# A decoder layer on one core: ScalarE copies both banks of the transposed probabilities for the second pair of every round, VectorE none of them

## The chip, the cores and the metric

The kernel runs on one core of a Trainium2 chip. The metric is device time in microseconds, from one launch of the program. The engines are TensorE (PE in the profile, its weight loads PEld), VectorE (DVE), ScalarE (ACT), GpSimd (POOL) and SyncE, which issues the transfers (SP). Each engine runs its own instructions in program order and waits on semaphores that the others raise.

## The reference, cut to what matters

A post-norm decoder layer over a batch of 8 elements, 256 tokens of 256 features each: causal self-attention with 16 heads and one shared set of keys and values, then cross-attention with 16 heads and a weight `g` computed from the distances between boxes, then a decision-tree feed-forward. The lines that the change bears on:

```python
sim = jnp.einsum('bhid,bjd->bhij', q, k) * SCALE
attn = jax.nn.softmax(sim, axis=-1)
out = jnp.einsum('bhij,bjd->bhid', attn, v)
...
a = jnp.einsum('bhqd,bhkd->bhqk', q, k) / jnp.sqrt(jnp.float32(D_K))
mn = jax.nn.softmax(jnp.log(jnp.clip(g, 1e-06, None)) + a, axis=-1)
out = jnp.einsum('bhqk,bhkd->bqhd', mn, v).reshape(b, nq, H * D_V)
```

## The kernel before

The program sets up, then runs `body(b, last)` once for each of the 8 batch elements, then the feed-forward. Every engine has its own written-out list of instructions; nothing is scheduled automatically, so the order on an engine is the order of the code.

Heads are handled in pairs. An element has 16 pairs: 0 to 7 are self-attention, 8 to 15 (called `CH + p`) cross-attention. Each attention runs in five rounds `r`: round `r` makes the scores of pairs 2r and 2r+1 and finishes pairs 2r-2 and 2r-1. Here the even pair is the first of a round, the odd pair the second. One pair goes through these steps:

1. TensorE writes the scores into four banks of PSUM, `psS` (`scores1`, L444, and `masks1`, L451; `scores2`, L648). VectorE takes row maxima (L926, L927; L1038).
2. ScalarE takes exponentials into `ee` (L1378; L1426). In cross-attention VectorE then multiplies by `g` and sums (`products2`, L1048, four instructions for a pair).
3. VectorE takes the reciprocal of the sums (`rec`, L959, L1052), and GpSimd scales `ee` by it (L1598, two instructions for a pair).
4. TensorE transposes the probabilities, 128 by 128 at a time, into `psT` (`transposes`, L507). `psT` has two banks, one for each head of the pair. It is not doubled, so the transposes of the next pair wait until both banks have been copied.
5. The two banks are copied into `pt` in SBUF by `take_probs`: bank 0 by ScalarE (L1343, raises `s_pta`), bank 1 by VectorE (L947, raises `s_ptv`). A bank's copy has 384 columns in self-attention, where the causal half leaves one block out, and 512 in cross-attention.
6. TensorE multiplies `pt` with the values into `psO` (`values`, L533, eight matmuls for a pair). The values of both pairs of a round follow each other, behind the second transposes. Then `take_out` brings them to `o_t`: VectorE in self-attention (L963), ScalarE in cross-attention (L1432).

Other work is threaded between these steps: TensorE's projections (L370, L542, L549), ScalarE's copies of the next element's queries (L1334, L1335), sines of the distances (L1347) with a table load ahead, VectorE's scaling of distances (L865, L872, L873). Between the two attentions stands the relational stage, in which TensorE makes `g` in 16 pieces (L466, L477) and VectorE floors each (`relational`, L953) together with the layer norm. The scores of the first cross-attention pair wait for the pieces that lie in their banks.

Of the kernel before, what the change touches and what calls it, by code (L numbers as in the profile page):

```python
# [17 lines left out]
ACT = mybir.ActivationFunctionType  # L18
# [38 lines left out]
NPAIR = 2 * CH  # L57


def decoder(nc, a):  # L60

    with ExitStack() as ctx:
        def sb(name, shape, dt=F32):
            return ctx.enter_context(nc.sbuf_tensor(name, shape, dt))

        def sem(name):
            return ctx.enter_context(nc.semaphore(name))
# [79 lines left out]
        pt = sb("pt", [P, 2, 2, 512])  # L147
# [30 lines left out]
        psT = ctx.enter_context(nc.psum_tensor("psT", [P, 2, 512], F32))  # L178
# [22 lines left out]
        s_pta, s_ptv, s_pv = sem("s_pta"), sem("s_ptv"), sem("s_pv")  # L201
# [36 lines left out]
        def taken(b, u):  # L238

            return through(b, u, RING[u])  # L240
# [12 lines left out]
        def bank_of_values(p):  # L253
            return psO[:, 1, (p % 2) * S:(p % 2 + 1) * S]
# [3 lines left out]
            return 4 * (c % 4) + 2 * (c // 4)  # L258

        ROUNDS = CH // 2 + 1  # L260
        PARTS = 4


# [90 lines left out]
        def _(pe):  # L354
# [76 lines left out]
            def scores1(b, p):  # L431

                if p == 0:
                    pe.wait_ge(s_ring_v, taken(b - 1, SS))
                    pe.wait_ge(s_ring_a, taken(b - 1, KT))
                if p == 1:
                    pe.wait_ge(s_ring_v, taken(b - 1, SST))
                if p >= 2:
                    pe.wait_ge(s_exp, b * 4 * NPAIR + 4 * (p - 1))
                for t in range(NT):  # L440
                    for hh in range(2):
                        rows = slice(hh * DH, (hh + 1) * DH)
                        o, n = score_place(p, t, hh)
                        nc.tensor.matmul(o, q_t[rows, p, t * P:(t + 1) * P], kb[rows, 0:n], start=(t == 0), stop=False)  # L444
# [9 lines left out]
            def body(b, last):  # L454
                def relational(n, constant_first):

                    pe.wait_ge(s_feat, b * PARTS + n // 2 + 1)
                    if n == 0:
# [31 lines left out]
                def transposes(p, first):  # L490
                    i = first + p
                    pe.wait_ge(s_pn, NT * (b * NPAIR + i) + 1)
                    if i == 0:
                        pe.wait_ge(s_ring_a, taken(b, XK[1]))
                    if i == CH:
                        pe.wait_ge(s_ring_v, taken(b, REL[7] + 1))
                    if i >= 1:
                        pe.wait_ge(s_pta, b * NPAIR + i)
                        pe.wait_ge(s_ptv, b * NPAIR + i)
                    for t in range(NT):  # L500
                        if t == 1:
                            pe.wait_ge(s_pn, NT * (b * NPAIR + i) + 2)
                        for hh in range(2):
                            for j in range(t + 1 if first == 0 else NT):
                                lo = (t + 2 * j) * P if j == 0 or first else 2 * P
                                src = ee[:, i % 4, t, hh, NULLS + j * P:NULLS + (j + 1) * P]
                                mm = nc.tensor.transpose(psT[:, hh, lo:lo + P], src, ident[:, :])  # L507
                    mm.then_inc(s_tr, 1)

                def values(p, first):  # L510
                    i = first + p
                    pe.wait_ge(s_pta, b * NPAIR + i + 1)
                    pe.wait_ge(s_ptv, b * NPAIR + i + 1)
                    if first == 0 and p == 0:
                        pe.wait_ge(s_ring_a, taken(b, XV[0]))
                    if first == 0 and p == 2:
                        pe.wait_ge(s_ring_a, taken(b, XV[2]))
                    if first and p == 0:
                        pe.wait_ge(s_ring_a, taken(b, XQ[2] if last else KV))
                    if first and 2 <= p < CH - 2 and p % 2 == 0 and not last:  # L520
                        pe.wait_ge(s_ring_a, taken(b, QRY[p - 2]))
                    if p >= 2 and p % 2 == 0:
                        pe.wait_ge(s_ot if first == 0 else s_ota, b * CH + p)
                    for j in range(NT):
                        for hh in range(2):
                            h = 2 * p + hh
                            o = bank_of_values(p)[hh * DH:(hh + 1) * DH, :]
                            if first == 0:
                                lhs, rhs = v1[:, j, :], pt[:, i % 2, hh, j * S:j * S + S - j * P]
                                o = o[:, j * P:S]  # L530
                            else:
                                lhs, rhs = v2[:, j, h * DH:(h + 1) * DH], pt[:, i % 2, hh, j * S:(j + 1) * S]
                            mm = nc.tensor.matmul(o, lhs, rhs, start=(j == 0), stop=(j == NT - 1))  # L533
                    mm.then_inc(s_pv, 1)
# [18 lines left out]
                def first_out(c):  # L553
                    pe.wait_ge(s_ot, b * CH + c + 1)
                    project_out(bank_of(OUT1), wout, c, True)

                pe.wait_ge(s_ctx, 16 * b + 16)
                if b == 0:
                    pe.wait_ge(s_xwk, 16)
                    pe.wait_ge(s_seq, 1)  # L560
                for r in range(ROUNDS):
                    if 1 <= r < ROUNDS - 1:
                        scores1(b, 2 * r)
# [3 lines left out]
                    if b == 0 and r == 1:  # L567
                        pe.wait_ge(s_xwv, 16)
                    if r == ROUNDS - 1:
                        first_out(2)  # L570
# [63 lines left out]
                def scores2(p):  # L634
                    i = CH + p
                    if p == 0:
                        pe.wait_ge(s_ring_a, taken(b, XQ[0]))
                        pe.wait_ge(s_ring_v, taken(b, REL[6] + 1))
                    if p == 2:
                        pe.wait_ge(s_ring_a, taken(b, XQ[1]))  # L640
                    if p == 4:
                        pe.wait_ge(s_ring_a, taken(b, XQ[3]))
                    if p >= 2:
                        pe.wait_ge(s_exp, b * 4 * NPAIR + 4 * (i - 1))
                    for t in range(NT):
                        for hh in range(2):
                            rows = slice(hh * DH, (hh + 1) * DH)
                            mm = nc.tensor.matmul(psS[:, 2 * (i % 2) + hh, t * S:(t + 1) * S],  # L648
                                                  q_t[rows, p, t * P:(t + 1) * P], kx[rows, p, :], start=True, stop=True)
                    mm.then_inc(s_sc, 1)  # L650
# [4 lines left out]

                for r in range(ROUNDS):
                    if r < ROUNDS - 1:
                        scores2(2 * r)
# [5 lines left out]
                    if r == 0:  # L664
                        project(b, XQ[1], xwq, 1, xc_t)
                        project(b, XQ[2], xwq, 2, xc_t)
                    elif r == ROUNDS - 1:
                        if not last:
# [138 lines left out]
        def _(dve):  # L807
# [49 lines left out]
            def distance_floor(b, n):  # L857
                dve.wait_ge(s_abs, (b + 1) * PARTS + n + 1)
                nc.vector.tensor_tensor(part(n), part(n), v_i[:, :].unsqueeze(1).broadcast_to([P, 4, S]),
                                        ALU.max).then_inc(s_fmax, 1)  # L860

            def scaled(b, n, then):

                dve.wait_ge(s_fln, (b + 1) * PARTS + n + 1)
                then(nc.vector.scalar_tensor_tensor(part(n), part(n), fconst[:, 0:1],  # L865
# [73 lines left out]
            def body(b, last):  # L939
                then, links = chain(s_v, LINKS0 + b * LINKS1)  # L940

                def take_probs(i, n):

                    dve.wait_ge(s_tr, b * NPAIR + i + 1)
                    if i >= 2:
                        dve.wait_ge(s_pv, b * NPAIR + i - 1)
                    nc.vector.tensor_copy(pt[:, i % 2, 1, 0:n], psT[:, 1, 0:n]).then_inc(s_ptv, 1)  # L947
# [326 lines left out]
            for u in range(TREES):  # L1274
                decide(u)
                visited(u)
                if u >= PAR and u % PAR < 3:
                    n = u // PAR - 1
# [12 lines left out]
        def _(act):  # L1291
# [21 lines left out]
            def log_distances(b, n):  # L1313
                act.wait_ge(s_fmax, (b + 1) * PARTS + n + 1)
                nc.scalar.activation(part(n), part(n), ACT.Ln).then_inc(s_fln, 1)  # L1315
# [21 lines left out]
            def body(b, last):  # L1337
                def take_probs(i, n):

                    act.wait_ge(s_tr, b * NPAIR + i + 1)  # L1340
                    if i >= 2:
                        act.wait_ge(s_pv, b * NPAIR + i - 1)
                    nc.scalar.activation(pt[:, i % 2, 0, 0:n], psT[:, 0, 0:n], ACT.Copy).then_inc(s_pta, 1)  # L1343

                def sine(n):
                    act.wait_ge(s_frac, b * PARTS + n + 1)
                    nc.scalar.activation(part(n), part(n), ACT.Sin, scale=TWO_PI).then_inc(s_feat, 1)  # L1347
# [176 lines left out]
            separable_part(1, 2).then_inc(s_split, 1)  # L1524
            for n in range(PARTS):
                log_distances(-1, n)
# [201 lines left out]
```

## Time and profile before

| | |
|---|---|
| median of 3 runs | 1155.57 us (1154.41 to 1156.15) |
| profiled execution | 1156.25 us; span of its instructions 1154.5 us |
| TensorE busy | 1078.8 us, 93% of the span |
| VectorE busy | 828.1 us, 72% |
| ScalarE busy | 649.4 us, 56% |
| GpSimd busy | 384.6 us, 33% |
| granted TensorE clock, mean | 0.988 |

Busy time is the sum over the whole span; the engines overlap, and their shares say nothing of which of them the others wait for at a given place. The span is 1.75 us shorter than the execution's own time, which also holds what lies around the instructions. The elements repeat: the copies of one element stand 107.9 us behind those of the element before.

### The profile page before, as it was taken

Reading aid. Unit: us, or ns where it says so; the run is one execution under the profiler, and the core shown is the slowest. Engines: PE = TensorE matmul, PEld = TensorE weight load, DVE = VectorE, ACT = ScalarE, POOL = GpSimd, SP = SyncE. Lnnn points to the kernel's source line nnn. Section 1 sums busy time; section 2 is a strip of 40 time slices with the busy share of each in tenths; the row PEclk is TensorE's granted clock in tenths of the full one; section 3 lists DMA queues with packets and bytes.
Section 4 is the critical chain, followed back from the end, with each engine's and each line's share of the span. In section 5 each row is a group of like instructions: output and inputs, shape, how many; then the busy total and the mean of one; then the engine's idle time right before and its main releaser. Section 6 shows DMA issues by size and latency. Waiting matters only on the chain.

```text
span 1154.5 us, 19489 instructions
## 1 busy us (share of the span) xinstructions
PE 1078.8 (93%) x7089; PEld 793.4 (69%) x7105; DVE 828.1 (72%) x1940; ACT 649.4 (56%) x1554; POOL 384.6 (33%) x443
## 2 busy tenths in 40 slices
PE   5799999899999999999999899999997899999997
PEld 4577767776777677777767776777685466666665
DVE  5979878978887888779878978887888223343333
ACT  6875675767487658665675767477635212121210
POOL 0451453355245605551553355245505000000000
PEclk9799999999999999999999999999999899999999
DMA  8211000100010010001000100000040000000000
GB/s 285 66 35 52 11 1 19 32 11 1 21 31 11 1 51 11 1 2 50 11 1 20 33 11 1 28 15 1 2 151 1 1 1 0 19 1 19 1 19 19
DMA packets 14649, 30.05 MB, mean 26 GB/s; under 512 B 4762, under 2 KB 8346, under 8 KB 12954
## 3 DMA queue, kind: packets, MB, share of 16 engines
q1 hardware_dynamic: 14554, 28.80, 7.9%
q8 instruction: 57, 0.93, 0.3%
q14 instruction: 38, 0.31, 0.1%
HBM read 25.03 MB, written 3.77 MB: 25 GB/s over the span
## 4 chain that ended last, share of the span: by engine, by line
PE 58%; DVE 21%; ACT 12%; issue 7%; POOL 1%; DMA 1%; SPq 0%; another core or an unknown queue 0%; POOLq 0%; DVEq 0%; ACTq 0%
PE psO L533 8%; PE psS L758 8%; PE psO L370 7%; PE psO L783 7%; PE psT L507 7%; PE psO L549 7%; DVE g L953 4%; PE psS L648 4%; PE psO L542 4%; DVE ee L1048 3%; ACT ee L1378 3%; ACT ee L1426 2%; PE psS L444 2%; ACT feat L1315 2%; DVE xn L872 2%
## 5 line engine op out<-in xcount | busy, mean ns | idle before, releaser
L1598 POOL TENSOR_TENSOR ee<-ee,rec 128x512 f32<-128x512 f32 (+1 forms) x256 | 238.7, 943 | 183.7 <-DVE rec L1052 183.7
L507 PE MATMUL psT<-ident,ee 128*128 128x128 f32 x896 | 121.8, 276 | 24.8 <-ACT pt L1343 15.1
L1550 ACT ACTIVATE g<-psS,inb 128x512 f32<-128x512 f32 x64 | 43.7, 687 | 168.5 <-DVE g L1235 151.5
L1378 ACT ACTIVATE ee<-psS,sbias,q_r 128x130 f32<-128x130 f32 (+1 forms) x256 | 128.8, 528 | 16.7 <-DVE sbias L935 15.8
L1048 DVE CUSTOM_DVE_ANT_0 ee<-ee,g 128x256 f32<-128x256 f32 x256 | 117.7, 514 | 28.5 <-ACT ee L1426 28.0
L507 PEld LDWEIGHTS psT<-ident,ee 128*128 128x128 f32 x896 | 98.7, 141 | 55.0 <-issue 32.1
L1426 ACT ACTIVATE ee<-psS,nmx 128x256 f32<-128x256 f32 x256 | 104.2, 496 | 40.8 <-DVE nmx L1038 40.7
L533 PE MATMUL psO<-pt,v 128*64 128x256 f32 (+1 forms) x1024 | 116.5, 361 | 8.7 <-DVE pt L947 7.0
L1343 ACT ACTIVATE pt<-psT 128x512 f32<-128x512 f32 (+1 forms) x128 | 70.3, 549 | 93.8 <-PE psT L507 92.8
L758 PE MATMUL psS<-g,w_a 128*128 128x512 f32 x256 | 117.0, 600 | 0.8 <-ACT g L1540 0.8
L783 PE MATMUL psO<-w_b,g 128*128 128x256 f32 x512 | 115.6, 379 | 0.0
L533 PEld LDWEIGHTS psO<-pt,v 128*64 128x64 f32 x1024 | 67.6, 136 | 59.9 <-issue 22.9
L783 PEld LDWEIGHTS psO<-w_b,g 128*128 128x128 f32 x512 | 97.3, 190 | 16.1
L1598 POOL TENSOR_TENSOR pn<-ee,rec 128x4 f32<-128x4 f32 x128 | 71.5, 559 | 100.6 <-DVE rec L959 100.6
L1235 DVE TENSOR_SCALAR g<-psS,inb 128x512 bf16<-128x512 f32 x32 | 24.0, 751 | 108.0 <-PE psS L758 108.0
L947 DVE COPY pt<-psT 128x512 f32<-128x512 f32 (+1 forms) x128 | 78.9, 616 | 18.0 <-PE psT L507 18.0
L1571 POOL TENSOR_TENSOR g<-g,mhalf 128x4 f32<-128x4 f32 x4 | 4.0, 1007 | 242.4 <-DVE g L1266 242.4
L758 PEld LDWEIGHTS psS<-g,w_a 128*128 128x128 f32 x256 | 49.0, 193 | 49.7 <-issue 48.2
L1571 POOL TENSOR_TENSOR ln_r<-ln_v,mhalf 128x2 f32<-128x2 f32 x24 | 16.7, 696 | 197.9 <-DVE ln_v L824 197.9
L1038 DVE TENSOR_REDUCE nmx<-psS 128x4 f32<-128x1024 f32 x64 | 76.7, 1209 | 2.1 <-PE psS L648 2.1
L1249 DVE SCALAR_TENSOR_TENSOR g<-psT,inb,g 128x512 f32<-128x512 f32 x64 | 45.1, 747 | 40.2 <-PE psT L770 19.4
L648 PE MATMUL psS<-kx,q_t 64*128 64x256 f32 x512 | 63.8, 388 | 8.6 <-DVE g L953 8.6
(172 smaller groups left out, 2126.9 us busy)
## 6 DMA issues: line engine op xcount, KB each, us to landing
w_b<-lr_d SPq DMA_DIRECT2D x24, 192.0 KB
inb<-in_x SPq DMA_DIRECT2D x8, 256.0 KB, 2.7
inb<-in_x_t SPq DMA_DIRECT2D x8, 256.0 KB, 2.7
inb<-in_box_i SPq DMA_DIRECT2D x8, 256.0 KB, 3.4
inb<-in_ctx_t SPq DMA_DIRECT2D x8, 256.0 KB, 3.0
w_a<-in_w_in SPq DMA_DIRECT2D x1, 2048.0 KB, 8.9
w_b<-in_w SPq DMA_DIRECT2D x1, 2048.0 KB, 8.3
out<-g SPq DMA_DIRECT2D x16, 128.0 KB, 1.8
```

The lines of the kernel that those rows point to most:

```text
L370: mm = nc.tensor.matmul(o[:, cc * S:(cc + 1) * S], w[:, k, c * P:(c + 1) * P], src[:, k, :], start=(k == 0), stop=(k == KD - 1))
L507: mm = nc.tensor.transpose(psT[:, hh, lo:lo + P], src, ident[:, :])
L533: mm = nc.tensor.matmul(o, lhs, rhs, start=(j == 0), stop=(j == NT - 1))
L549: mm = nc.tensor.matmul(o[:, t * D:(t + 1) * D], o_t[:, c, t * P:(t + 1) * P], w[:, c, :], start=(c == 0 and t == 0), stop=(c == CH - 1 an ...
L648: mm = nc.tensor.matmul(psS[:, 2 * (i % 2) + hh, t * S:(t + 1) * S], q_t[rows, p, t * P:(t + 1) * P], kx[rows, p, :], start=True, stop=True)
L758: mm = nc.tensor.matmul(psS[:, 2 * (u % 2) + c, :], w_in[:, k, w * P:(w + 1) * P], x_cols[n % 2][:, k, :], start=(k == 0), stop=(k == KD - 1))
L783: mm = nc.tensor.matmul(o, m_t[u % 2][:, c, t * P:(t + 1) * P], w_2[:, 2 * tree + c, :], start=first, stop=final)
L947: nc.vector.tensor_copy(pt[:, i % 2, 1, 0:n], psT[:, 1, 0:n]).then_inc(s_ptv, 1)
L1048: steps.append(nc.vector.tensor_tensor_reduce(e, e, g[:, t, 2 * p + hh, :], 1.0, 0.0, ALU.mult, ALU.add, psum_e[:, i, 2 * t + hh:2 * t + h ...
L1378: nc.scalar.activation(ee[:, p % 4, t, hh, 0:n], psS[:, 2 * (p % 2) + hh, lo:lo + n], ACT.Exp, bias=sbias[:, p, j:j + 1], scale=q_r[:, t, ...
L1426: nc.scalar.activation(ee[:, i % 4, t, hh, NULLS:NULLS + S], psS[:, 2 * (i % 2) + hh, t * S:(t + 1) * S], ACT.Exp, bias=nmx[:, i, 2 * t + ...
L1598: return nc.gpsimd.tensor_tensor(dst, ee[:, i % 4, t, :, lo:lo + n], rec[:, i, 2 * t:2 * t + 2].unsqueeze(2).broadcast_to([P, 2, n]), ALU. ...
```

## The change

For odd pairs ScalarE copies both banks of `psT` in one instruction, 128 partitions by 768 columns in self-attention and 1024 in cross-attention. VectorE's `take_probs` returns at once for them. For even pairs nothing changes. TensorE's waits on `s_ptv` count even pairs alone; its waits on `s_pta` stay. No other instruction is added, removed or placed elsewhere. In the changed file the lines stand 9 to 14 lower.

```diff
+        def copies_both(i):
+            return i % 2 == 1 and 0 <= i < NPAIR
+
+        def halves_copied(b, i):
+
+            n = sum(1 for w in range(NPAIR) if not copies_both(w))
+            return b * n + sum(1 for w in range(i + 1) if not copies_both(w))
...
                     if i >= 1:
                         pe.wait_ge(s_pta, b * NPAIR + i)
-                        pe.wait_ge(s_ptv, b * NPAIR + i)
+                        pe.wait_ge(s_ptv, halves_copied(b, i - 1))
...
                     pe.wait_ge(s_pta, b * NPAIR + i + 1)
-                    pe.wait_ge(s_ptv, b * NPAIR + i + 1)
+                    pe.wait_ge(s_ptv, halves_copied(b, i))
...
                 def take_probs(i, n):
 
+                    if copies_both(i):
+                        return
                     dve.wait_ge(s_tr, b * NPAIR + i + 1)
...
-                    nc.scalar.activation(pt[:, i % 2, 0, 0:n], psT[:, 0, 0:n], ACT.Copy).then_inc(s_pta, 1)
+                    if copies_both(i):
+                        nc.scalar.activation(pt[:, i % 2, :, 0:n], psT[:, :, 0:n], ACT.Copy).then_inc(s_pta, 1)
+                    else:
+                        nc.scalar.activation(pt[:, i % 2, 0, 0:n], psT[:, 0, 0:n], ACT.Copy).then_inc(s_pta, 1)
```

On ScalarE, the end of self-attention (rounds 3 and 4: the copies of pairs 5, 6 and 7 are the three `pt<-psT`). Before:

```order
L1343 ACTIVATE pt<-psT 128x384 [waits s_pv,s_tr]
L1378 ACTIVATE ee,psum_e<-psS,sbias,q_r 128x130 [waits s_tr,s_bias]
L1378 ACTIVATE ee,psum_e<-psS,sbias,q_r 128x130
L1378 ACTIVATE ee,psum_e<-psS,sbias,q_r 128x258 x2
L1343 ACTIVATE pt<-psT 128x384 [waits s_pv,s_tr]
L1347 ACT_TABLE_LOAD
L1347 ACTIVATE feat<-feat 128x1024 [waits s_frac]
L1343 ACTIVATE pt<-psT 128x384 [waits s_pv,s_tr]
L1347 ACTIVATE feat<-feat 128x1024 [waits s_frac] x2
```

The same place on ScalarE now:

```order
L1355 ACTIVATE pt<-psT 128x2x384 [waits s_pv,s_tr]
L1392 ACTIVATE ee,psum_e<-psS,sbias,q_r 128x130 [waits s_tr,s_bias]
L1392 ACTIVATE ee,psum_e<-psS,sbias,q_r 128x130
L1392 ACTIVATE ee,psum_e<-psS,sbias,q_r 128x258 x2
L1357 ACTIVATE pt<-psT 128x384 [waits s_pv,s_tr]
L1361 ACT_TABLE_LOAD
L1361 ACTIVATE feat<-feat 128x1024 [waits s_frac]
L1355 ACTIVATE pt<-psT 128x2x384 [waits s_pv,s_tr]
L1361 ACTIVATE feat<-feat 128x1024 [waits s_frac] x2
```

The first and the third copy read two banks; nothing stands in another place. On VectorE, round 1 of cross-attention (the sums and reciprocal of pair 10, the copy of pair 9, then the products of pair 11). Before:

```order
L1048 ISA ee,psum_e<-ee,g 128x256
L1048 ISA psum_e 128x1
L1052 RECIPROCAL rec<-psum_e 128x4 [waits s_v]
L947 COPY pt<-psT 128x512 [waits s_pv,s_tr]
L1048 ISA ee,psum_e<-ee,g 128x256 [waits s_exp]
```

The same place on VectorE now:

```order
L1059 ISA ee,psum_e<-ee,g 128x256
L1059 ISA psum_e 128x1
L1063 RECIPROCAL rec<-psum_e 128x4 [waits s_v]
L1059 ISA ee,psum_e<-ee,g 128x256 [waits s_exp]
L1059 ISA psum_e 128x1
```

The copy is gone, and the next products stand directly behind the reciprocal, with their wait for ScalarE's exponentials as before.

## Rows read from the trace of the kernel before

**Rows 1.** Page, part 1: busy time, share of the span and instructions of each engine.

```profile
PE 1078.8 (93%) x7089; PEld 793.4 (69%) x7105; DVE 828.1 (72%) x1940; ACT 649.4 (56%) x1554; POOL 384.6 (33%) x443
```

**Rows 2.** Waits over the span: who waited for whom, us in total, times, longest.

```profile
PE psO L533 <- DVE pt L947: 7.0, 10, 1.0
```

**Rows 3.** Groups by shape: busy us, mean ns of one, idle before them.

```profile
L1343 ACT ACTIVATE pt<-psT 128x512 f32<-128x512 f32 x64 | 38.9, 608 | 36.7 <-PE psT L507 35.7
...
L1343 ACT ACTIVATE pt<-psT 128x384 f32<-128x384 f32 x64 | 31.4, 490 | 57.1 <-PE psT L507 57.1
...
L947 DVE COPY pt<-psT 128x512 f32<-128x512 f32 x64 | 43.4, 679 | 4.3 <-PE psT L507 4.3
...
L947 DVE COPY pt<-psT 128x384 f32<-128x384 f32 x64 | 35.4, 554 | 13.7 <-PE psT L507 13.7
```

**Rows 4.** Timeline, third element, self-attention round 2: start us, length us, instructions.

```profile
282.12 0.50 ACT L1343 ACTIVATE pt<-psT 128x384 f32<-128x384 f32 x1
...
283.36 1.52 PE L533 MATMUL psO<-pt,v 128*64 128x256 f32 x16
```

**Rows 5.** Timeline, the same element, round 3; brackets: idle before, releaser.

```profile
290.21 0.50 ACT L1343 ACTIVATE pt<-psT 128x384 f32<-128x384 f32 x1
...
290.76 0.63 PEld L533 LDWEIGHTS psO<-pt,v 128*64 128x64 f32 x8 [0.21 <-ACT pt L1343]
```

**Rows 6.** Chain that ended last, in order of time, the same element, self-attention round 4.

```profile
294.76 1.28 ACT L1347
296.05 1.06 ACT feat L1347
297.11 0.39 ACT pt L1343
...
297.54 0.90 PE psO L533 x8
...
298.53 0.69 DVE o_t L963
```

**Rows 7.** Timeline, the same element, end of the relational stage.

```profile
317.73 2.00 PE L648 MATMUL psS<-kx,q_t 64*128 64x256 f32 x16 [1.29 <-DVE g L953]
```

**Rows 8.** Timeline, the same element, cross-attention rounds 1 and 2.

```profile
331.50 0.60 ACT L1343 ACTIVATE pt<-psT 128x512 f32<-128x512 f32 x1
...
331.99 1.56 ACT L1426 ACTIVATE ee<-psS,nmx 128x256 f32<-128x256 f32 x4
...
332.82 2.22 POOL L1598 TENSOR_TENSOR ee<-ee,rec 128x512 f32<-128x512 f32 x2 [2.88 <-DVE rec L1052]
...
333.48 1.08 PE L533 MATMUL psO<-pt,v 128*64 128x256 f32 x8 [0.57 <-DVE pt L947]
333.59 0.56 DVE L1048 CUSTOM_DVE_ANT_0 ee<-ee,g 128x256 f32<-128x256 f32 x1 [0.25 <-ACT ee L1426]
...
334.08 1.25 DVE L1048 CUSTOM_DVE_ANT_0 ee<-ee,g 128x256 f32<-128x256 f32 x1
...
338.11 0.60 ACT L1343 ACTIVATE pt<-psT 128x512 f32<-128x512 f32 x1
...
339.09 1.04 PE L507 MATMUL psT<-ident,ee 128*128 128x128 f32 x8
```

**Rows 9.** Timeline, the same element, cross-attention rounds 2 and 3.

```profile
342.40 0.46 DVE L1048 CUSTOM_DVE_ANT_0 ee<-ee,g 128x256 f32<-128x256 f32 x1 [0.35 <-ACT ee L1426]
...
348.05 0.60 ACT L1343 ACTIVATE pt<-psT 128x512 f32<-128x512 f32 x1
...
348.74 1.07 PE L507 MATMUL psT<-ident,ee 128*128 128x128 f32 x8 [0.33 <-issue]
...
353.46 0.84 ACT L1432 ACTIVATE o_t<-psO,vec 128x256 f32<-128x256 f32 x2 [0.19 <-PE psO L533]
```

**Rows 10.** Timeline, last element, cross-attention rounds 2 to 4.

```profile
879.91 1.08 PE L533 MATMUL psO<-pt,v 128*64 128x256 f32 x8 [1.01 <-DVE pt L947]
...
889.94 0.42 PEld L507 LDWEIGHTS psT<-ident,ee 128*128 128x128 f32 x4 [0.18 <-POOL ee L1598]
```

## The prediction

> **What bounds the kernel now.** I read the busy shares first, then the chain of work that ended last, then the timeline around each copy. By the shares VectorE is the fuller of the two copying engines, 72% against 56% [rows 1]; that says where there is room, not who waits. The chain says who: it runs through TensorE for most of an element, through VectorE in the relational stage, and crosses ScalarE at a few places. So each of the eight odd copies of an element is asked two things: does TensorE wait for VectorE's half now (a gain), and does anything wait for ScalarE's next instruction (a loss). I look at the third element, from 256 to 364 us, which stands for the first seven; the last, which prepares no next element, is looked at apart.
>
> **What is removed and added.** 64 of VectorE's copies go, 32 of 554 ns and 32 of 679 ns, 39 us of busy time. The only direct wait of the values matmuls for them is 7.0 us in ten places, 0.57 us at pair 9 of seven elements and 1.01 us at three pairs of the last [rows 2, 8, 10]. The trace has no ScalarE copy of 768 or 1024 columns out of PSUM. Its copies of 384 and 512 take 490 and 608 ns [rows 3], so 118 ns for 128 columns, 0.92 ns a column; 768 columns then take 490 + 354 = 844 ns and 1024 take 608 + 472 = 1080 ns. That is 0.35 and 0.47 us more for each. The sine of 1024 columns, SBUF to SBUF, took 1.06 us [rows 6], so much below 1080 is not to be had: that is the lower bound. The upper bound is two copies one behind the other, 0.49 and 0.61 us more. I take the slope, since the sine is near it. ScalarE: Activation LUTs in the Trainium skill (section "What ACT_TABLE_LOAD costs") gives an ACTIVATE with immediate operands as 186 ns plus 0.833 ns a column, by which the two would grow by 0.32 and 0.43 us, and the sum below would be about 9.3 us instead of 10.2.
>
> **Self-attention, pairs 1 and 3.** Pair 3's copy ends at 282.62 and TensorE begins the values of the round, pair 2 first, at 283.36 [rows 4]: a projection stands between, and 0.35 us more is covered. Pair 1 is alike, and in cross-attention the values of pairs 11 and 15 also come later than the longer copy. If that cover were gone, each would cost its 0.35 or 0.47 us. VectorE's freed time is worth nothing here, since its next instruction, a reciprocal, waits for ScalarE's exponentials.
>
> **Pair 5: +0.35 us.** Its copy starts late, behind the exponentials of pair 6, and ends at 290.71; TensorE's weight load for its values starts at 290.76 and had waited for just this [rows 5]. No other work stands between, so all of the lengthening lands on TensorE, and the rest of the round follows it.
>
> **Pair 7: +0.35 us.** ScalarE takes pair 6, then a table load (1.28 us), then a sine (1.06 us), and only then pair 7. The chain goes through that copy, TensorE's values at 297.54 and VectorE's `take_out` at 298.53 [rows 6]. From there VectorE works through the distances, the layer norms and the pieces of `g` without a pause that would absorb a delay, and TensorE's first cross scores wait 1.29 us for it at 317.73 [rows 7]. VectorE's own copy of pair 7 was over before, and VectorE idled until `take_out`. So round 4 begins 0.35 us late through pair 5, and ends 0.70 us late. Over eight elements: 8 x 0.70 = 5.6 us.
>
> **Pair 9: a gain that does not last.** Here VectorE's copy is late, behind the products of pair 10, and TensorE waits 0.57 us for it [rows 8]. ScalarE's copy, from 331.50 and 1.08 us long, would end by 332.58, before TensorE is done with pair 8; the 0.57 us is gained. But ScalarE's exponentials of pair 11, before from 331.99 to 333.55, end 0.47 us later, and VectorE's products of pair 11 started at 333.59, 0.25 us idle, on just these [rows 8]. They cannot use the freed 0.68 us. How much of the 0.47 us stays is open: these products overlap GpSimd's two scaling instructions, and one of them took 1.25 us where the others take about 0.42, so part of a later start would be waited out anyway. The ends are 0 and 0.47; I take 0.25, about half. The maxima of pair 12, its exponentials and the copy of pair 10 (338.11, then 338.36 to 338.96) follow, and the transposes of pair 11, which TensorE began at 339.09 and could now begin 0.57 earlier, wait until about 339.05 [rows 8]. The gain is used up after six microseconds, and ScalarE and VectorE are 0.25 us late.
>
> **Pairs 11 and 13: +0.6 us.** Pair 11's copy puts another 0.47 us ahead of the exponentials of pair 13, and the products of pair 13, idle 0.35 us for them at 342.40 [rows 9], come up to 0.72 us later; with GpSimd again in between, I take 0.5 of a range from 0.25 to 0.72. The maxima and exponentials of pair 14 follow, then the copy of pair 12, which ended at 348.65; TensorE's transposes of pair 13 waited 0.33 us for it already, to 348.74 [rows 9]. That is +0.5 us on TensorE. Pair 13's own 0.47 us comes on top on ScalarE, ahead of the exponentials of pair 15, the query copies and `take_out` of pairs 12 and 13 at 353.46, which idled 0.19 us for TensorE [rows 9]; an instruction there starts about 0.1 us before the one ahead of it ends (331.50 + 0.60 against 331.99, [rows 8]), so the slack is nearer 0.3 than 0.19; between the 0.5 us that TensorE has anyway and 0.5 + 0.47 - 0.19 = 0.78 I take 0.6 us in all. The key transposes wait for that `take_out`, and behind them TensorE runs without a gap to the end of the element. Seven elements: 7 x 0.6 = 4.2 us.
>
> **The last element.** Without the query work the loop of exponentials, products and maxima is itself the chain. I put +0.25 us for each of pairs 9 and 11, as above; at pair 13 the 1.01 us falls away, but the next transposes wait for GpSimd's half of pair 14 (889.94, [rows 10]), so little of it is kept: +0.4 us together.
>
> **Sum.** 5.6 + 4.2 + 0.4 = 10.2 us on the profiled execution's 1156.25 us (a span of 1154.5 and 1.75 around it): 1166.4 us. The median of the runs shown is 0.68 us lower, so a median of 1165.8 would be the same forecast.
>
> **The rivals.** *VectorE was the limit: faster.* If the engine with the larger share holds the others back, each freed copy lets the next VectorE instruction and its followers start sooner. What speaks for it is the 7.0 us of TensorE's waits; kept whole, with every longer ScalarE copy covered, they give 1149.2 us. Against it: behind seven of the eight odd copies VectorE's next instruction was waiting for another engine or is not awaited. It decides at pair 9: faster if the products of pair 11 start no later than before, slower if they start with the exponentials. Perfetto Trace Analysis in the Trainium skill (sections "Identifying the Most-Contended Engine" and "Optimizing Scalar/DVE Operations") says to relieve the engine of highest occupancy first, and that when VectorE is saturated moving work to ScalarE may pay; by that rule this rival would win, but 72% over stages with different limits is not saturation at these eight places.
>
> *Only self-attention pays: slower by less.* If GpSimd's overlap swallows the 0.47 us at pairs 9 and 11, cross-attention comes out even: 1156.25 + 5.6 = 1161.9 us. For it: the 1.25 us product [rows 8]. Against it: pair 13's copy adds its own 0.47 us behind a wait that is there already.
>
> *A two-bank copy costs like two.* 0.49 and 0.61 us: self-attention 8 x 0.98 = 7.8, cross-attention about 0.85 in seven elements, 6.0, the last 0.5; 1170.6 us. For it: no row reads two banks in one instruction. Against it: the fixed part of a copy, 490 - 384 x 0.92 = 137 ns [rows 3], is paid once for each instruction in the rows there are, whatever its columns.
>
> *All is covered: no change.* Would need TensorE not to be waiting at 290.76 and 297.54; the rows say that it is. About 1156 us. That the change would not do what it says is out: the instructions are those described.
>
> **How the numbers follow.** Chances: the forecast 0.53, only self-attention 0.20, two copies' price 0.12, all covered 0.08, faster 0.07. A measurement of this kernel can tell about 0.2%, 2.3 us. The first three are slower by more, so slower 0.85, same 0.08, faster 0.07. The range goes from 1159 us (one of the two self-attention delays alone, 8 x 0.35 = 2.8) to 1171 us (two copies' price).
>
> **What would show each step.** In the changed kernel's profile: ScalarE's two-bank copies near 0.84 and 1.08 us; TensorE's values of pair 5 starting about 0.35 us later behind their transposes than now; `take_out` of pair 6 0.7 us later in its element; no wait of the values matmuls for VectorE's copies, in exchange for longer ones for ScalarE's; the products of pair 11 starting right behind the exponentials; the transposes of pair 13 waiting about 0.8 us instead of 0.33; elements 109.2 us apart instead of 107.9. The prediction is wrong if the copies are much dearer or cheaper than the slope says, if VectorE's earlier start reorders its overlap with GpSimd to the good, or if a wait further on that I took for passed on has slack.

## Result and the profile after

The changed kernel takes **1167.04 us** (median of 6 runs, 1165.53 to 1169.09), the kernel before 1155.85 us beside it (6 runs, 1154.41 to 1156.73). The ratio is **1.0097 [1.0087, 1.0108]**: slower by 11.2 us. The forecast was 1166.4 us for the profiled execution, which took 1166.93: 10.2 us more were forecast, 10.7 came. The total is right by luck, as two of its terms are not: an element's self-attention costs nearly twice what was put there, its cross-attention a quarter, and the two errors nearly cancel.

Busy time moved as described, from VectorE to ScalarE. Page of the changed kernel, part 1 (before: [rows 1]):

```profile
PE 1081.9 (93%) x7089; PEld 793.0 (68%) x7105; DVE 781.6 (67%) x1876; ACT 670.5 (58%) x1554; POOL 384.8 (33%) x443
```

VectorE lost 46.5 us, ScalarE gained 21.1, and the kernel became slower. The groups by shape show the price of a copy (before: [rows 3]):

```profile
L1355 ACT ACTIVATE pt<-psT 128x1024 f32<-128x1024 f32 x32 | 33.4, 1044 | 37.0 <-PE psT L516 36.1
...
L1355 ACT ACTIVATE pt<-psT 128x768 f32<-128x768 f32 x32 | 25.9, 808 | 0.0
...
L1357 ACT ACTIVATE pt<-psT 128x512 f32<-128x512 f32 x32 | 19.1, 597 | 1.3 <-PE psT L516 0.9
...
L1357 ACT ACTIVATE pt<-psT 128x384 f32<-128x384 f32 x32 | 15.7, 490 | 57.4 <-PE psT L516 57.4
```

Doubling 384 columns adds 318 ns, doubling 512 adds 447: 0.83 and 0.87 ns a column, where the forecast had 0.92. The fixed part is paid once for two banks.

The waits over the whole span, us in total, times, longest (before: [rows 2]):

```profile
PE psO L542 <- ACT pt L1355: 5.9, 16, 0.5
PE psO L542 <- ACT v L1381: 5.2, 16, 0.4
```

The 7.0 us for VectorE's half are gone. In their place stand 5.9 us for ScalarE's two-bank copies, which the forecast expected, and 5.2 us for something it did not name: 16 waits, two in each element, for `v` at L1381, ScalarE's copy of a projection for cross-attention (`cross_values`). The timeline of the third element shows them at pairs 1 and 3 (start us, length us):

```profile
276.14 0.81 ACT L1355 ACTIVATE pt<-psT 128x768 f32<-128x768 f32 x1
276.83 0.61 ACT L1381 ACTIVATE v<-psO 128x512 f32<-128x512 f32 x1
277.59 1.52 PE L542 MATMUL psO<-pt,v 128*64 128x256 f32 x16 [0.28 <-ACT v L1381]
...
284.78 0.81 ACT L1355 ACTIVATE pt<-psT 128x768 f32<-128x768 f32 x1
285.47 0.61 ACT L1381 ACTIVATE v<-psO 128x512 f32<-128x512 f32 x1
286.33 1.52 PE L542 MATMUL psO<-pt,v 128*64 128x256 f32 x16 [0.38 <-ACT v L1381]
```

The values of pairs 0 and 2 are written into the PSUM bank from which this `v` is copied, so TensorE waits for the copy (`pe.wait_ge(s_ring_a, taken(b, XV[0]))` and `XV[2]`, in `values`). On ScalarE that copy stands directly behind pair 1's or pair 3's. It begins 0.69 us behind it (284.78, 285.47), in the kernel before 0.37 us. Before, the wait was there too, with nothing to see. These are the rows of the kernel before around [rows 4], the projection and the copy of `v`:

```profile
281.41 1.88 PE L542 MATMUL psO<-xwv,inb 128*128 128x512 f32 x4
...
282.49 0.61 ACT L1367 ACTIVATE v<-psO 128x512 f32<-128x512 f32 x1
```

The projection ends at 283.29, the copy of `v` at 283.10, and TensorE's values begin at 283.36, 0.26 us behind `v`; after the change they begin 0.25 us behind it (286.08, 286.33). So the values were free to start by both conditions within 0.02 us of each other, if the 0.25 us behind `v` held before as it did after. The projection did cover the longer copy of pair 3; it did not cover the instruction queued behind that copy.

At pairs 5 and 7 TensorE waits for the copy itself, as forecast (timeline):

```profile
294.05 0.87 PE L542 MATMUL psO<-pt,v 128*64 128x256 f32 x8 [0.28 <-ACT pt L1355]
...
301.15 0.87 PE L542 MATMUL psO<-pt,v 128*64 128x256 f32 x8 [0.46 <-ACT pt L1355]
```

In cross-attention (before: [rows 8, 9]), the copy of pair 9, the exponentials and products of pair 11, GpSimd's scaling of pair 10, then transposes of pair 11, products and transposes of pair 13:

```profile
335.10 1.02 ACT L1355 ACTIVATE pt<-psT 128x1024 f32<-128x1024 f32 x1
335.43 1.95 PE L542 MATMUL psO<-pt,v 128*64 128x256 f32 x16
...
336.02 1.56 ACT L1440 ACTIVATE ee<-psS,nmx 128x256 f32<-128x256 f32 x4
...
336.42 2.04 POOL L1612 TENSOR_TENSOR ee<-ee,rec 128x512 f32<-128x512 f32 x2 [2.88 <-DVE rec L1063]
...
337.61 1.13 DVE L1059 CUSTOM_DVE_ANT_0 ee<-ee,g 128x256 f32<-128x256 f32 x1 [1.27 <-ACT ee L1440]
...
342.57 1.07 PE L516 MATMUL psT<-ident,ee 128*128 128x128 f32 x8
...
346.58 0.74 DVE L1059 CUSTOM_DVE_ANT_0 ee<-ee,g 128x256 f32<-128x256 f32 x1 [1.66 <-ACT ee L1440]
...
352.37 1.07 PE L516 MATMUL psT<-ident,ee 128*128 128x128 f32 x8 [0.45 <-ACT pt L1357]
```

The values run on without the 0.57 us pause. The products of pair 11 start right behind the exponentials, as forecast, but the first ends at 338.74, 0.28 us behind GpSimd's scaling (338.46); in [rows 8] the stretched product ended at 335.33, 0.29 us behind the scaling (335.04). They are tied to GpSimd more than to ScalarE, so most of ScalarE's delay goes nowhere.

Set against the kernel before at the same place of the third element, TensorE's delay grows like this (us, differences of start times in the two timelines, counted from the element's first transposes):

| values of pair 0 | pair 2 | pair 5 | pair 7 | pair 9 | transposes 11 | transposes 13 | transposes 15 |
|---|---|---|---|---|---|---|---|
| +0.30 | +0.61 | +0.92 | +1.24 | +0.49 | +1.12 | +1.26 | +1.38 |

Elements stand 109.28 us apart instead of 107.90.

### The profile page after: what moved, and what is told of

Read it like the earlier page. It is cut to its first block, busy times and chain, and to the rows that moved or that the text cites. A ratio compares the mean times of both kernels' runs of the same rounds, so it can differ in the third digit from the quotient of the medians.

```text
span 1165.1 us, 19369 instructions
## 1 busy us (share of the span) xinstructions
PE 1081.9 (93%) x7089; PEld 793.0 (68%) x7105; DVE 781.6 (67%) x1876; ACT 670.5 (58%) x1554; POOL 384.8 (33%) x443
## 4 chain that ended last, share of the span: by engine, by line
PE 42%; DVE 25%; ACT 21%; issue 9%; POOL 1%; DMA 0%; SPq 0%; another core or an unknown queue 0%; DVEq 0%; POOLq 0%; ACTq 0%
PE psS L767 8%; PE psO L792 7%; ACT ee L1392 6%; PE psO L542 6%; PE psO L558 5%; PE psO L379 5%; DVE g L964 4%; ACT ee L1440 4%; PE psT L516 4%; DVE ee L1059 3%; DVE feat L882 2%; ACT pt L1355 2%; DVE nmx L1049 2%; DVE xn L881 2%; ACT feat L1326 2%
## 5 line engine op out<-in xcount | busy, mean ns | idle before, releaser
L1612 POOL TENSOR_TENSOR ee<-ee,rec 128x512 f32<-128x512 f32 (+1 forms) x256 | 235.6, 931 | 187.6 <-DVE rec L1063 187.6
L1059 DVE CUSTOM_DVE_ANT_0 ee<-ee,g 128x256 f32<-128x256 f32 x256 | 107.6, 475 | 55.9 <-ACT ee L1440 55.6
L1355 ACT ACTIVATE pt<-psT 128x768 f32<-128x768 f32 (+1 forms) x64 | 59.3, 926 | 37.0 <-PE psT L516 36.1
L1357 ACT ACTIVATE pt<-psT 128x384 f32<-128x384 f32 (+1 forms) x64 | 34.8, 543 | 58.7 <-PE psT L516 58.3
```

The lines of the kernel that those rows point to most:

```text
L1059: steps.append(nc.vector.tensor_tensor_reduce(e, e, g[:, t, 2 * p + hh, :], 1.0, 0.0, ALU.mult, ALU.add, psum_e[:, i, 2 * t + hh:2 * t + h ...
L1355: nc.scalar.activation(pt[:, i % 2, :, 0:n], psT[:, :, 0:n], ACT.Copy).then_inc(s_pta, 1)
L1612: return nc.gpsimd.tensor_tensor(dst, ee[:, i % 4, t, :, lo:lo + n], rec[:, i, 2 * t:2 * t + 2].unsqueeze(2).broadcast_to([P, 2, n]), ALU. ...
```

## Experiments

Two theories go into the first three runs. Theory A is the reading above: each of the four odd self-attention pairs puts its lengthening on TensorE, at pairs 1 and 3 through the copy of `v`. Theory B is the prediction's: only pairs 5 and 7 do, and cross-attention brings the rest.

### Self-attention's pairs alone

```diff
-            return i % 2 == 1 and 0 <= i < NPAIR
+            return i % 2 == 1 and 0 <= i < CH
```

> ScalarE copies both banks for the odd pairs of self-attention alone (1, 3, 5, 7). Theory A, from the two traces: each of these four copies passes its 0.32 us on to TensorE, 1.24 us an element, 9.9 us in all, ratio about 1.0086, elements 109.1 us apart. Theory B, the prediction's: only pairs 5 and 7 pass it on, 0.70 us an element, 5.6 us, ratio about 1.0048, elements 108.6 apart. If VectorE were the limit it would be faster than before.

Measured: 1165.29 us (4 runs) against 1155.71, ratio 1.0086 [1.0072, 1.01], so 9.6 us; elements 109.13 us apart, 1.23 more than before. Theory B's 5.6 us lies below the interval (8.3 to 11.6 us) and is out.

### Cross-attention's pairs alone

```diff
-            return i % 2 == 1 and 0 <= i < NPAIR
+            return i % 2 == 1 and CH <= i < NPAIR
```

> ScalarE copies both banks for the odd pairs of cross-attention alone (9, 11, 13, 15). Theory A: 0.14 us an element and 0.3 us in the last, about 1.3 us, ratio 1.0011, elements 108.0 us apart. Theory B: 0.6 us an element, 4.6 us, ratio 1.0040, elements 108.5 apart. If VectorE were the limit in cross-attention: up to 7.0 us faster, ratio 0.994.

Measured: 1157.14 us (11 runs), ratio 1.0014 [1.0004, 1.0023], 1.4 us; elements 108.01 apart, 0.11 more. Theory B's 4.6 us lies above the interval (0.5 to 2.7 us). Together with the run above 11.0 us, the whole change's 11.2.

### Pairs 1 and 3 alone

```diff
-            return i % 2 == 1 and 0 <= i < NPAIR
+            return i in (1, 3)
```

> Both banks by ScalarE for pairs 1 and 3 alone. Theory A: ScalarE's copy of the cross-value projection stands behind the pair's copy, the values of the round wait for it because they write into the same PSUM bank, so 0.29 and 0.31 us an element, 4.8 us, ratio 1.0042, and in the profile the values of pairs 0 and 2 wait 0.28 and 0.38 us for that copy. Theory B: covered by the projection, no change, ratio within 0.001 of 1.

Measured: 1161.52 us (5 runs), ratio 1.0048 [1.0034, 1.0062]. The two pairs that the prediction called covered cost 5.8 us, by the interval 3.9 to 7.2. Most elements stand 108.53 us apart, 0.63 more than before, which over eight makes 5.0 us. The medians are the coarser measure: in the twelve traces of this document the first transposes begin between 50.4 and 54.9 us, behind a set-up that no edit touches. The wait is the same one; timeline of this run at pair 3:

```profile
284.02 0.81 ACT L1355 ACTIVATE pt<-psT 128x768 f32<-128x768 f32 x1
284.71 0.61 ACT L1381 ACTIVATE v<-psO 128x512 f32<-128x512 f32 x1
...
285.58 1.52 PE L542 MATMUL psO<-pt,v 128*64 128x256 f32 x16 [0.38 <-ACT v L1381]
```

### Pairs 5 and 7 alone

```diff
-            return i % 2 == 1 and 0 <= i < NPAIR
+            return i in (5, 7)
```

> ScalarE copies both banks of pairs 5 and 7 alone; the other pairs are copied as before. Both theories have these two on the path: 0.32 us each by the shorter copies of the change (808 against 490 ns), 0.64 us an element, 8 x 0.64 = 5.1 us, ratio 1.0044, elements 108.53 us apart. With pairs 1 and 3 (measured 1.0048) it should then make up self-attention alone (1.0086): delays that add. Rival: VectorE's work behind the output of pair 7 (distances, layer norm, pieces of g) has slack for part of it; then only pair 5 counts in full and the ratio is 1.0022 to 1.003, and the four pairs do not add.

Measured: 1161.59 us (5 runs) against 1155.79, ratio 1.005 [1.0036, 1.0064]; most elements 108.53 us apart, +0.63, as with pairs 1 and 3, and 0.63 + 0.63 is the 1.23 us of all four within 0.03. The delays add, and the slack behind pair 7 that the rival needs is not there.

### The changed kernel, with the copy of `v` ahead of the two-bank copy

The direct test of theory A: all eight pairs stay with ScalarE, and in rounds 1 and 2 its copy of the projection goes first.

```diff
+                    if 1 <= r < 3:
+                        cross_values(2 * r - 2)
                     if r >= 1:
                         take_probs(2 * r - 1, 3 * P)
                     if r == 0:
                         keys(0)
                         keys(1)
-                    elif r < 3:
-                        cross_values(2 * r - 2)
```

> The changed kernel, with ScalarE's copy of the cross-value projection put ahead of the two-bank copy in rounds 1 and 2 of self-attention. Theory A: the values of pairs 0 and 2 no longer wait, since the two-bank copy is not due before the values of pairs 1 and 3, 0.67 us later: 0.6 us an element comes back, 4.8 us, about 1162 us, ratio 1.0055, elements 108.7 us apart. If the wait at pairs 1 and 3 has another cause than the order on ScalarE, it stays at the changed kernel's 1167 us.

Measured: 1162.99 us (5 runs), ratio 1.0063 [1.0051, 1.0076]; elements 108.67 apart, 0.61 less than in the changed kernel. At pair 3 TensorE's values now follow the projection without a wait:

```profile
281.23 0.60 ACT L1381 ACTIVATE v<-psO 128x512 f32<-128x512 f32 x1
281.71 0.82 ACT L1355 ACTIVATE pt<-psT 128x768 f32<-128x768 f32 x1
...
282.44 1.52 PE L542 MATMUL psO<-pt,v 128*64 128x256 f32 x16
```

The two-bank copy is as long as in the changed kernel (0.82 us), and here it costs nothing. It was the place in the queue, not the length by itself.

### Pair 9 alone

```diff
-            return i % 2 == 1 and 0 <= i < NPAIR
+            return i == CH + 1
```

> Both banks by ScalarE for pair 9 alone. Theory A: the values of pair 9 start 0.74 us earlier, the transposes of pair 11 only 0.12 us earlier, because the copy of pair 10 ahead of them comes behind maxima and products that did not move; from there on the element is 0.12 us shorter or even, about 0 to -1 us in all, ratio 0.999 to 1.000. If the freed wait were kept, 0.57 us an element and 1.0 in the last, 5 us, ratio 0.9957.

Measured: 1156.49 us (10 runs) against 1156.0, ratio 1.0006 [0.9997, 1.0015]. In the third element TensorE is 0.78 us earlier at the values of pair 9, 0.15 at the transposes of pair 11 and 0.01 at those of pair 13. The gain is real and used up within two rounds, as the prediction had it; a gain that stays (ratio 0.9957) is out.

### Cross-attention alone, with more work for ScalarE

A redundant copy of bank 1 into a spare tile stands ahead of each two-bank copy. It doubles ScalarE's extra time (at pair 9 from 0.43 to 0.92 us) and leaves the order of everything else.

```diff
                     if copies_both(i):
+                        nc.scalar.activation(again[:, 0:n], psT[:, 1, 0:n], ACT.Copy)
                         nc.scalar.activation(pt[:, i % 2, :, 0:n], psT[:, :, 0:n], ACT.Copy).then_inc(s_pta, 1)
```

> As the kernel with cross-attention's odd pairs alone, but ScalarE copies bank 1 once more into a spare tile ahead of each two-bank copy, so each odd copy ends another 0.48 us later, 0.92 us later than before the change. Theory A (VectorE's products are held by GpSimd's scaling anyway, so a later start at pair 11 costs nothing until GpSimd is done, 0.7 us after the start in the changed kernel): the transposes of pair 11 stand where they do with cross-attention alone, within 0.1 us; pair 13's products lose their first 0.3 us of delay the same way; the rest is paid behind pair 13; 0.6 to 0.8 us an element in all, ratio about 1.005. A theory of costs that pass through in full: the transposes of pair 11 0.48 us later than with cross-attention alone, 1.6 us an element, ratio 1.010.

Measured: 1162.63 us (4 runs) against 1156.0, ratio 1.0065 [1.0051, 1.0079]; elements 108.73 apart. At pair 9 (timeline):

```profile
332.45 0.60 ACT L1356 ACTIVATE again<-psT 128x512 f32<-128x512 f32 x1
332.94 1.02 ACT L1357 ACTIVATE pt<-psT 128x1024 f32<-128x1024 f32 x1
...
333.78 2.04 POOL L1614 TENSOR_TENSOR ee<-ee,rec 128x512 f32<-128x512 f32 x2 [2.88 <-DVE rec L1064]
333.85 1.57 ACT L1442 ACTIVATE ee<-psS,nmx 128x256 f32<-128x256 f32 x4
334.02 1.08 PE L543 MATMUL psO<-pt,v 128*64 128x256 f32 x8 [0.15 <-ACT pt L1357]
...
335.45 0.65 DVE L1060 CUSTOM_DVE_ANT_0 ee<-ee,g 128x256 f32<-128x256 f32 x1 [1.75 <-ACT ee L1442]
```

The exponentials come 0.49 us later than with the single two-bank copy, and the product is shorter by as much: 0.65 us instead of 1.13, with its end again 0.28 us behind GpSimd (335.82, 336.10). Nothing of the 0.49 us reaches ScalarE's next round: its copy of pair 10 begins 7.88 us behind the transposes of pair 9 here (331.35, 339.23) and in the run with the cross pairs alone (328.69, 336.57). The transposes of pair 11 come 0.22 us later than in that run, counted from the element's first transposes, against an expected 0.1; TensorE's values now wait 0.15 us for the copy, which is the likely reason and not shown. An element grows by 0.83 us, slightly more than the 0.6 to 0.8 expected and about half of the 1.6 of costs that pass through in full. Of these, 0.61 arise behind the transposes of pair 13, whose longer copy stands ahead of `take_out` with no GpSimd between.

### The order on ScalarE, with the copying of before

The trace of before has a larger wait than the 7.0 us for VectorE's copies [rows 2]: that of the transposes for ScalarE's copies of the pair ahead of them (waits over the span: us in total, times, longest):

```profile
PE psT L507 <- ACT pt L1343: 15.1, 10, 2.4
```

The even cross pair's copy stands behind exponentials, pair 7's behind a table load and a sine [rows 6]. Here no pair is copied by ScalarE alone. The cross copy moves ahead of the exponentials; a sine of one column takes the table load, and pair 7's copy goes ahead of the first long sine.

```diff
+                    if r >= 1:
+                        take_probs(CH + 2 * r - 2, 4 * P)
                     if r < ROUNDS - 1:
                         exponentials2(2 * r, 0)
-                    if r >= 1:
-                        take_probs(CH + 2 * r - 2, 4 * P)
...
                     if r == ROUNDS - 1:
-                        sine(0)
+                        nc.scalar.activation(warm[:, :], ident[:, 0:1], ACT.Sin)
                     if r >= 1:
                         take_probs(2 * r - 1, 3 * P)
+                    if r == ROUNDS - 1:
+                        sine(0)
```

> The kernel before (each engine copies one bank of every pair) with two moves on ScalarE: the even pair's copy of cross-attention stands ahead of the exponentials of the next pair instead of between them, and pair 7's copy ahead of the first sine, whose table load is taken by a one-column sine while ScalarE waits. Theory A (what counts is when ScalarE's copies are done at pairs 7, 8 and 12): pair 7's values 0.3 us earlier in eight elements, the transposes of pair 9 about 0.4 us and those of pair 13 0.33 us earlier in seven, 5 to 8 us faster, ratio 0.993 to 0.996. If the chain through maxima and exponentials sets the pace, the moves give nothing in cross-attention and at most 2.5 us in self-attention, ratio 0.998.

Measured: 1147.34 us (5 runs), ratio 0.9925 [0.9913, 0.9938], slightly more than expected. The transposes of pair 9, in the kernel before:

```profile
330.40 1.07 PE L507 MATMUL psT<-ident,ee 128*128 128x128 f32 x8 [1.45 <-ACT pt L1343]
```

and in this one:

```profile
327.65 1.07 PE L517 MATMUL psT<-ident,ee 128*128 128x128 f32 x8 [0.73 <-DVE pt L959]
```

Half of the wait is gone. What is left ends with VectorE's copy. No run sets the two moves apart; in the third element pair 7's values come 0.2 us earlier, the transposes of pair 9 another 0.7, and 1.26 us of all are left at the end of the element (106.64 us apart).

### The same order, with the cross pairs on ScalarE

The moves of the run above, and `copies_both` for `CH <= i < NPAIR`.

> The same two moves, and in cross-attention ScalarE copies both banks for the odd pairs. Theory A: as the moves alone, plus or minus 0.1 us an element, ratio within 0.0015 of the kernel with the moves alone; with the copy of pair 8 earlier, the gain at pair 9 may be kept, 0.5 us an element more, ratio 0.003 lower.

Measured: 1146.21 us (4 runs), ratio 0.9914 [0.99, 0.9927]; the interval does not set it apart from the run above. In the third element it is 0.30 us ahead of that run at the transposes of pair 13 and 0.07 us behind it at those of pair 15. The loss lies at the key transposes (TensorE's transposes of the next element's keys, `kd`), which wait for `take_out` (timeline):

```profile
346.44 1.06 ACT L1356 ACTIVATE pt<-psT 128x1024 f32<-128x1024 f32 x1
...
349.72 0.94 ACT L1449 ACTIVATE o_t<-psO,vec 128x256 f32<-128x256 f32 x2
...
350.72 0.44 PE L410 MATMUL psS<-ident,kd 128*128 128x128 f32 x2 [0.26 <-ACT o_t L1449]
```

### The same order, with pairs 9 and 11 on ScalarE

Against the run above:

```diff
-            return i % 2 == 1 and CH <= i < NPAIR
+            return i in (CH + 1, CH + 3)
```

> The two moved instructions of the order run (no self-attention pair on ScalarE alone), and ScalarE copies both banks of pairs 9 and 11, not of 13 and 15. Theory: in the version with all four cross pairs TensorE was 0.3 us further ahead of the order run at the transposes of pair 13 and lost that behind them, since pair 13's longer copy puts off ScalarE's query copies and outputs, for which the key transposes wait. With pair 13 left to VectorE the lead stays: about 0.3 us an element less than the order run, elements 106.3 us apart, ratio 0.989 to 0.991. Rival: the lead is lost at the next wait for GpSimd or ScalarE whoever copies pair 13; then elements 106.6 to 106.7 us apart and ratio 0.992 to 0.993.

Measured: **1142.96 us** (4 runs, 1142.89 to 1143.07) against 1155.79, ratio **0.989 [0.9877, 0.9904]**; elements 106.42 apart. The best version here, 1.1% below the kernel before and about 2% below the change as made. The key transposes have no wait:

```profile
345.37 0.63 ACT L1358 ACTIVATE pt<-psT 128x512 f32<-128x512 f32 x1
...
348.40 0.84 ACT L1449 ACTIVATE o_t<-psO,vec 128x256 f32<-128x256 f32 x2
...
349.29 0.44 PE L410 MATMUL psS<-ident,kd 128*128 128x128 f32 x2
```

So the copies of pairs 9 and 11 are worth moving, once ScalarE's order lets them, and that of pair 13 is not. Pair 15 went back to VectorE as well; the timelines show nothing there: against the run above, TensorE in the third element is level at the transposes of pair 14 (+0.05 us), 0.29 us earlier at those of pair 15, and still 0.30 at the next element's first.

Against the order alone the profiled executions differ by 4.6 us, and not all of that is the copies' doing. Of it 1.4 us lie in the set-up, 1.2 in the first seven elements and 1.1 in the last one up to the values of its pair 15; the other 0.9 come behind them. To the copies go about 2.3 us, 0.2%.

## Why the prediction was right in its total and wrong in two terms

- **A copy's price.** Forecast 844 and 1080 ns, measured 808 and 1044: +0.32 and +0.45 us instead of +0.35 and +0.47. The slope was taken between two groups of [rows 3] of which one mixed copies: the 512-column mean was 608 ns, while the even pairs alone give 597. ScalarE: Activation LUTs in the Trainium skill (section "What ACT_TABLE_LOAD costs") has a formula, the one in the prediction, by which the two shapes are estimated at 826 and 1039 ns. The trace agrees within 18 ns (808 and 1044), and with one fixed part for an instruction. The rival "a two-bank copy costs like two" (0.98 and 1.21 us) is out.
- **Pairs 1 and 3: wrong.** The failed step is "a projection stands between, and 0.35 us more is covered". It asked whether TensorE waits for this copy and stopped there. The instruction behind it in ScalarE's queue, the copy of `v`, was awaited by the same values, with no slack. Measured +0.30 and +0.31 us an element, 8 x 0.61 = 4.9 us (5.8 by the run of these pairs alone, within its interval), where the sum had nothing.
- **Pairs 5 and 7: right.** +0.31 and +0.32 us instead of +0.35, and both passed on whole.
- **Pair 9: the mechanism was right.** The gain of 0.57 us is there, and is used up at the transposes of pair 11. Of the carried delay, put at 0.25 us, less stayed: the transposes of pair 13 stand where they stood.
- **Pairs 11 and 13: the size was wrong.** The failed term is "I take 0.5 of a range from 0.25 to 0.72" for the products of pair 13. Measured at the transposes of pair 13: +0.03 us from the transposes of pair 9 on (+1.23 to +1.26), with a wait of 0.45 us where 0.8 was forecast. GpSimd's scaling swallowed it. The last step, pair 13's own copy ahead of `take_out`, was put at 0.1 and measured 0.12. In all 0.15 us an element instead of 0.6.
- **The last element.** Its cross part was put at +0.4 us and measured 0.49: TensorE's delay grew from 1.24 us at the transposes of pair 9 to 1.73 at the values of pair 15; in the run with the cross pairs alone it grew by 0.37 there. How much of it reaches the end stays open: in the changed kernel 1.42 us are left at the end of the span, and the feed-forward behind differs by about as much between runs (with self-attention alone 1.62 became 0.60).
- **The sum.** An element grew by 1.38 us, forecast 1.30: 1.23 + 0.15 against 0.70 + 0.60. The likeliest case's time came out by luck, since the two errors nearly cancel, on a path that lay between it and the rival "only self-attention pays", whose reason (GpSimd's overlap) was the true one for the cross pairs. "All is covered" is out as well: each odd self-attention pair passed its delay on.
- **"VectorE was the limit"** is out: 46.5 us less on VectorE and 1% slower. The rule of Perfetto Trace Analysis in the Trainium skill (sections "Identifying the Most-Contended Engine" and "Optimizing Scalar/DVE Operations") would have had this rival win; the runs went the other way, and 72% was not saturation here. The last experiment shows where moving work to ScalarE does pay: at two pairs of sixteen, and with its queue in another order.

## What to carry to other kernels

When an instruction on an in-order engine gets longer, look at every instruction queued behind it up to the next idle gap, and ask who awaits each; the cover of the instruction itself proves nothing for them. A wait that ends at the same moment as other work leaves no row, so work out the slack of each condition of a start, not only of the one that the profile names. Choose the engine for a copy place by place, and try its position in the queue first: that was worth 0.75% here. The choice of engine then gave 0.35% more by the medians at two pairs of sixteen, about 0.2% by the timelines; made for all eight odd pairs in the old order, it cost 1%.

## What was not expected of the hardware

A product of VectorE (two operands in SBUF) that meets GpSimd's scaling does not run slower in proportion; it ends 0.28 us after GpSimd does, however late it started: 1.13 us long in the changed kernel and 0.65 us in the run with more ScalarE work, 0.41 to 0.43 us without GpSimd. Each of the 31 stretched products of the changed kernel ends 0.28 us behind a scaling, by their starts and lengths in its timeline. SBUF — State Buffer in the Trainium skill (section "SBUF: two separate sides") has GpSimd and a VectorE operation with two operands in SBUF share a port pair as an exclusive lock, taken by whichever starts first for its whole instruction. The trace agrees, in that none of the 31 ends before the scaling that it met. Reading [rows 8] so would have sized the cross term: a later exponential costs nothing as long as the product begins at least 0.14 us before GpSimd ends (0.42 less 0.28, an estimate).

The other side can be seen as well, though no run tested it: GpSimd's two instructions took 2.22 us in [rows 8], where a product began during the first of them, and 2.04 us after the change.
